# Transposed tiles held in SBUF for the first product, a shorter split of the norms, and set-up work on GpSimd

## The edit

- Six more tiles are multiplied in the first stage: quarter j//2 of chunks 0 to 5. Their f16 parts go to three other buffers (`held`: half of R2, adj_rows, work), stay there, and are multiplied two chunks later, in chunk j+2, when the row sums of that quarter are known (`add_held`, sum in bank 5, on top of what `part_y` has). The tile is still stored to DRAM, for the later products. The product stage now loads and multiplies 14 tiles instead of 20.
- The sum of layer 3, the scaling of two weights, the 24 small operations for the selection matrices, and four more small operations move from VectorE to GpSimd, one after the other as soon as the constants are in; VectorE waits for all of them after chunk 1.
- The split of the norms has four operations instead of seven, with factors made once (`less3`).
- The loops over chunks of the first stage are unrolled on TensorE, ScalarE and VectorE.

```diff
--- before.py
+++ after.py
...
 SHIFT_MAX = 60000.0
+HELD = 3
+HOLDS = NCH - CPQ
 FIRST_RING = 3
...
         neg_half = sb("neg_half", [P, P])
-        frm = adj_rows[0:NB, 0:2 * JD * P].rearrange("b (a i p) -> b a i p", a=2, i=JD)
-        frm_t = adj_rows[0:NB, 2 * JD * P:3 * JD * P].rearrange("b (i p) -> b i p", i=JD)
         fscale = sb("fscale", [P, NB])
...
         qst = sb("qst", [P, 2, HEADS, CH], f16)
+        q_words = qst[:, :, :, :].rearrange("p s h n -> p (s h n)").bitcast(f32)
+        frm = q_words[0:NB, 0:2 * JD * P].rearrange("b (a i p) -> b a i p", a=2, i=JD)
+        frm_t = q_words[0:NB, 2 * JD * P:3 * JD * P].rearrange("b (i p) -> b i p", i=JD)
         sq_h, sq_m = (qst[:, 0, i, :].bitcast(bf16) for i in range(2))
         sq_r = adj_rows[:, 5 * CH:6 * CH]
-        sq_c = adj_rows[:, 6 * CH:7 * CH]
         sq3 = maskb[:, 0, :]
...
         sel3 = sb("sel3", [P, JD])
+        less3 = sb("less3", [P, 2])
         top8 = sb("top8", [P, 2, 8])
...
                 for t in (adj_rows[:, :], R2[:, 0:N], R2[:, N:2 * N])]
+        held = [t.bitcast(f16).rearrange("p (a c n) -> p a c n", a=2, c=TC)
+                for t in (R2[:, 0:N], adj_rows[:, :], work[:, :])]
         part_y = maskb[:, :, :].rearrange("p s n -> p (s n)").bitcast(f32)
...
         part_kept = sem("part_kept")
+        held_used = sem("held_used")
+        held_kept = sem("held_kept")
+        setup = sem("setup")
         x_ready = [sem(f"x_ready{k}") for k in range(6)]
...
-        first_tiles = [(j, q) for j in range(NCH) for q in range(j // 2, TQ)]
-        FIRST_LOADS = len(first_tiles) // TQ
+        def is_held(j, q):
+            return j < HOLDS and q == j // 2
+        def first_quarter(j):
+            return min(j // 2 + 1, RES)
+        def converted(j, q):
+            return held[j % HELD] if is_held(j, q) else tiles16[:, 2 + q % 2]
+        first_tiles = [(j, q) for j in range(NCH) for q in range(first_quarter(j), TQ)]
+        first_loads = [len(first_tiles[q::TQ]) for q in range(TQ)]
         first_uses = [sum(q != RES for u, (j, q) in enumerate(first_tiles) if u % TQ == slot)
...
         N_MADE = 2 + 8 + 1 + HEADS
+        N_SETUP = 5 + 6 * HEADS + 4
...
             sp.wait_ge(rows_summed, NCH * TQ - 1)
-            sp.wait_ge(adjT_out[0], 16)
+            sp.wait_ge(adjT_out[1], 16)
             load_first(0)
...
             sp.wait_ge(rows_summed, NCH * TQ)
-            sp.wait_ge(adjT_out[1], 16)
+            sp.wait_ge(adjT_out[0], 32)
             load_first(1)
...
+            pool.wait_ge(consts_in, N_CONSTS)
+            chain = Count(pool, setup)
+            chain.link(pool.tensor_tensor(frm_t[:, :, :], frm[:, 0, :, :], frm[:, 1, :, :], ALU.mult))
+            chain.link(pool.tensor_tensor(frm_t[:, :, :], frm_t[:, :, :], frm[:, 0, :, :], ALU.mult))
+            chain.link(pool.tensor_tensor(frm_t[:, 0, :], frm_t[:, 0, :], frm_t[:, 1, :], ALU.add))
+            chain.link(pool.tensor_tensor(frm_t[:, 0, :], frm_t[:, 0, :], frm_t[:, 2, :], ALU.add))
+            pool.sem_inc(fs_summed, 1)
+            chain.link(pool.tensor_scalar(w_sb[:, 4:6, :], w_sb[:, 4:6, :], SPLIT, None, ALU.mult))
+            for h in range(HEADS):
+                own = slice(C * h, C * (h + 1))
+                for w, (d0, d1, low) in enumerate(((1, 3, 2), (1, 2, 3))):
+                    for a, d, sign in ((0, d0, -1.0), (0, d1, -1.0), (1, low, 1.0)):
+                        o = C * ((h + d) % 4)
+                        chain.link(pool.tensor_scalar(sel[own, w, h, a, o:o + C], ident[own, own], sign, None,
+                                                      ALU.mult))
+            chain.link(pool.tensor_scalar(bqk_neg[:, :], bqk[:, :], -SPLIT, None, ALU.mult))
+            chain.link(pool.tensor_scalar(bqk[:, :], bqk[:, :], SPLIT, None, ALU.mult))
+            chain.link(pool.tensor_copy(ident16[:, :], ident[:, :]))
+            chain.link(pool.tensor_copy(identb[:, :], ident[:, :]))
+            assert chain.value() == N_SETUP
             def fetch_segments(b):
...
+            def add_held(j):
+                q = j // 2
+                pe.wait_ge(x_ready[K_AGG1], 2 * q + 2)
+                if j >= 1:
+                    pe.wait_ge(held_kept, j)
+                if q > 0:
+                    pe.matmul(bank(5), ident[:, :], part_y[:, j * CH:(j + 1) * CH], start=True, stop=False,
+                              skip_group_check=True)
+                for c in range(TC):
+                    ins = times_block(bank(5), op_A, q * TC + c, held[j % HELD], c, q == 0 and c == 0, c == TC - 1)
+                ins.then_inc(held_used, 1)
             def turn_chunk(j, p, first):
...
                         add_part(j, p, q - 1)
+                    if j >= CPQ and q == (2 if j % 2 == 0 else 0):
+                        add_held(j - CPQ)
                 if p > 0:
...
             pe.transpose(PS[:, 6 * CH:6 * CH + NB], frm_t[:, 0, :], ident[0:NB, 0:NB]).then_inc(fs_turned, 1)
-            for p in range(1, NCH // 2):
-                with pe.Fori(2 * p, 2 * p + 2) as j:
-                    turn_chunk(j, p, False)
+            for j in range(2, NCH):
+                turn_chunk(j, j // 2, False)
             pe.wait_ge(bank_split, NCH * TQ * TC)
+            pe.wait_ge(held_kept, HOLDS)
+            pe.wait_ge(setup, N_SETUP)
...
                     else:
-                        n = FIRST_LOADS + later_loads(k, q) + (0 if is_kept(k, q) else 1)
+                        n = first_loads[q] + later_loads(k, q) + (0 if is_kept(k, q) else 1)
                         pe.wait_ge(tile_in[q], j * 16 + 16 * n)
...
-                    q0 = j // 2 if k == K_AGG1 else 0
+                    q0 = first_quarter(j) if k == K_AGG1 else 0
                     if q0 > 0:
...
                 act.wait_ge(bank_split, t * TC + TC)
-                act.dma_start(adjT[ds(t * P, P), :],
-                              tiles16[:, 2 + q % 2, :, :, :].rearrange("p a c n -> p (a c n)"))\
+                act.dma_start(adjT[ds(t * P, P), :], converted(t // TQ, q).rearrange("p a c n -> p (a c n)"))\
                     .then_inc(adjT_out[q % 2], 16)
...
                     act.wait_ge(part_used, parts_before(j, p))
+                if is_held(j, q) and j >= HELD:
+                    q_was = (j - HELD) // 2
+                    act.wait_ge(held_used, j - HELD + 1)
+                    act.wait_ge(adjT_out[q_was % 2], 16 * (2 * (j - HELD) + q_was // 2 + 1))
                 for c in range(TC):
                     act.wait_ge(bank_turned, j * (TQ * TC) + (q * TC + c + 1))
-                    act.activation(tiles16[:, 2 + q % 2, 0, c, :], bank(c % 4), ACT.Copy, scale=SPLIT)\
+                    act.activation(converted(j, q)[:, 0, c, :], bank(c % 4), ACT.Copy, scale=SPLIT)\
                         .then_inc(bank_copied, 1)
...
                         act.activation(part_y[:, ds(j * CH, CH)], bank(7), ACT.Copy).then_inc(part_kept, 1)
+                    if j >= CPQ and q == (3 if j % 2 == 0 else 1):
+                        act.wait_ge(held_used, j - CPQ + 1)
+                        act.activation(part_y[:, ds((j - CPQ) * CH, CH)], bank(5), ACT.Copy).then_inc(held_kept, 1)
...
             copy_chunk(1, 0, False)
-            for p in range(1, NCH // 2):
-                with act.Fori(2 * p, 2 * p + 2) as j:
-                    copy_chunk(j, p, False)
+            for j in range(2, NCH):
+                copy_chunk(j, j // 2, False)
             store_tile(NCH * TQ - 1, TQ - 1)
             root_degrees(NCH - 1)
+            act.wait_ge(setup, N_SETUP)
...
                     dve.wait_ge(bank_copied, j * (TQ * TC) + (q * TC + c + 1))
-                    dve.scalar_tensor_tensor(tiles16[:, 2 + q % 2, 1, c, :], bank(c % 4), SPLIT,
-                                             tiles16[:, 2 + q % 2, 0, c, :], ALU.mult, ALU.subtract)\
+                    dve.scalar_tensor_tensor(converted(j, q)[:, 1, c, :], bank(c % 4), SPLIT,
+                                             converted(j, q)[:, 0, c, :], ALU.mult, ALU.subtract)\
                         .then_inc(bank_split, 1)
...
             link(dve.tensor_reduce(sel3[:, :], ident[:, :].rearrange("p (r i) -> p i r", r=4)[:, 0:JD, :], X_AX, ALU.add))
+            link(dve.scalar_tensor_tensor(less3[:, 0:1], sel3[:, 1:2], -1.0, sel3[:, 2:3], ALU.mult, ALU.subtract))
+            link(dve.tensor_scalar(less3[:, 1:2], sel3[:, 2:3], -1.0, None, ALU.mult))
             link(dve.max(top8[:, 0, :], ident[:, :]))
...
             next_rows(1)
-            dve.wait_ge(consts_in, N_CONSTS)
-            link(dve.tensor_tensor(frm_t[:, :, :], frm[:, 0, :, :], frm[:, 1, :, :], ALU.mult))
-            link(dve.tensor_tensor(frm_t[:, :, :], frm_t[:, :, :], frm[:, 0, :, :], ALU.mult))
-            link(dve.tensor_tensor(frm_t[:, 0, :], frm_t[:, 0, :], frm_t[:, 1, :], ALU.add))
-            link(dve.tensor_tensor(frm_t[:, 0, :], frm_t[:, 0, :], frm_t[:, 2, :], ALU.add))
-            dve.sem_inc(fs_summed, 1)
```

(29 more changed lines are left out.)

## The computation

```
def _lap_mul(A, x):
    d = 1.0 / jnp.sqrt(jnp.sum(A, axis=-1))
    return d[:, None] * (A @ (d[:, None] * x))
z = _lap_mul(A, x) @ W1 + b1
z = leaky_relu(z, 0.1)
sq = jnp.sum(z * z, axis=-1)
d2 = sq[:, None] + sq[None, :] - 2.0 * (z @ z.T)
...                                  # exp(-sqrt(d2)/2), the 4 nearest of each row kept as S
out = _lap_mul(S + A, x) @ W2 + b2
...                                  # layer 1: attention masked by adj == 0 (Wq, Wk, Wv, Ws, Wb)
...                                  # layer 2: adj @ x twice
scale = jnp.sum(d_list * filt * d_list, axis=0)     # layer 3: adj @ (scale * (adj @ (x @ W)))
```

## The kernel as it stood

| | before |
|---|---|
| median of 3 runs | 2887.03 us (2886.67 to 2887.56) |
| the profiled execution, its own time | 2885.47 us |
| span of the profiled execution | 2883.7 us |
| mean granted TensorE clock | 0.956 |
| PE busy | 2626.5 us (91%) |
| DVE busy | 1819.4 us (63%) |
| ACT busy | 1115.7 us (39%) |
| POOL busy | 1004.1 us (35%) |
| DMA, mean over the span | 229 GB/s |

### Profiler output for the unedited kernel

How to read it: one execution, slowest core, us unless ns; L and a number is a source line. 1 busy time by engine, 2 the same in 40 slices (tenths; PEclk the granted TensorE clock), 3 DMA queues, 4 the chain that set the end, 5 groups by cost and what they waited for, 6 DMA issues and landing times.

```text
span 2883.7 us, 43261 instructions
## 1 busy us (share of the span) xinstructions
PE 2626.5 (91%) x15701; PEld 1335.2 (46%) x15701; DVE 1819.4 (63%) x4062; ACT 1115.7 (39%) x1702; POOL 1004.1 (35%) x1310
## 2 busy tenths in 40 slices
PE   4557799799699898999999999999999999999998
PEld 4455544333244444545454545454544444444444
DVE  7899824799835697878878696969423324520122
ACT  3344410475300264566666656565672002100000
POOL 1000000255477104676667666676771000000000
PEclk7778899899899898999999999999999999999999
DMA  9899996398799621111212111111206979889796
GB/s 344 335 386 381 389 400 260 151 366 323 301 404 405 241 93 62 63 67 63 84 57 86 70 60 70 60 70 66 86 5 272 388 303 380 346 339 389 300 403 288
DMA packets 77795, 659.78 MB, mean 229 GB/s; under 512 B 9872, under 2 KB 18064, under 8 KB 43456
## 3 DMA queue, kind: packets, MB, share of 16 engines
q1 hardware_dynamic: 55808, 572.54, 50.3%
q10 hardware_dynamic: 12992, 71.31, 6.6%
q0 software_dynamic: 8832, 13.81, 1.6%
HBM read 513.97 MB, written 143.65 MB: 228 GB/s over the span
## 4 chain that ended last, share of the span: by engine, by line
PE 69%; DVE 13%; DMA 8%; POOL 4%; issue 4%; ACT 1%; DVEq 0%; ACTq 0%; POOLq 0%
PE PS L712 9%; PE PS L714 9%; PE PS L713 9%; PE PS L1021 8%; PE PS L928 8%; PE PS L999 7%; PE PS L1003 6%; DMA adjT_tiles<-tiles 6%; PE PS L1035 4%; POOL adj_rows L666 3%; DVE work L1554 3%; PE PS L705 2%; DVE near L1654 2%; DMA adj_rows<-scaled_x_rows,near 1%; POOL maskb L684 1%
## 5 line engine op out<-in xcount | busy, mean ns | idle before, releaser
L1654 DVE CUSTOM_DVE_ANT_0 near<-PS,tiles 128x512 bf16<-128x512 f32 x683 | 454.4, 686 | 60.6 <-PE PS L928 59.5
L684 POOL TENSOR_TENSOR work<-work 128x256 f32<-128x256 f32 x512 | 374.3, 769 | 310.4 <-ACT work L1269 159.7
L684 POOL TENSOR_TENSOR maskb<-maskb 128x256 f32<-128x256 f32 x504 | 369.5, 770 | 162.7 <-PE PS L1021 145.6
L712 PE MATMUL PS<-tiles,XA 128*128 128x512 f16 x976 | 376.9, 386 | 40.2 <-DMA tiles<-adjT_tiles 30.4
L1269 ACT ACTIVATE maskb<-PS,zero 128x512 f32<-128x512 f32 x512 | 331.7, 688 | 197.8 <-PE PS L1003 196.1
L928 PE MATMUL PS<-R,qst 128*128 128x512 f16 x1024 | 387.1, 384 | 21.4 <-DVE rs_part L1654 10.6
L1269 ACT ACTIVATE work<-PS,zero 128x512 f32<-128x512 f32 x512 | 330.5, 688 | 192.9 <-PE PS L1003 192.7
L999 PE MATMUL PS<-qst,R 128*128 128x256 f16 x2048 | 393.6, 274 | 4.1 <-ACT work L1269 2.8
L1003 PE MATMUL PS<-identb,tiles 128*128 128x256 bf16 x2048 | 391.9, 273 | 0.0
L713 PE MATMUL PS<-tiles,XA 128*128 128x512 f16 x976 | 375.7, 385 | 0.0
L714 PE MATMUL PS<-tiles,XA 128*128 128x512 f16 x976 | 375.1, 384 | 0.0
(11 more groups left out here) (249 smaller groups left out, 3662.0 us busy)
## 6 DMA issues: line engine op xcount, KB each, us to landing
tiles<-adjT_tiles SPq DMA_DIRECT2D x168, 2048.0 KB, 9.9
tiles<-in_adj_dram SPq DMA_DIRECT2D x34, 2048.0 KB, 10.5
adjT_tiles<-tiles ACTq DMA_DIRECT2D x32, 2048.0 KB, 7.5
key_segments<-tiles SPq DMA_DIRECT2D x32, 2048.0 KB, 6.7
adj_rows<-in_adj_dram SPq DMA_DIRECT2D x29, 2048.0 KB, 7.7
R<-adjT_tiles SPq DMA_DIRECT2D x2, 2048.0 KB, 10.9
query_chunks<-work SPq DMA_DIRECT2D x6, 512.0 KB, 2.6
qst<-query_chunks SPq DMA_DIRECT2D x6, 512.0 KB, 3.3
```

The lines of the kernel that those rows point to most:

```text
L684: pool.tensor_tensor(even[:, pr, part], even[:, pr, part], odd[:, pr, part], ALU.add).then_inc(paired, 1)
L712: pe.matmul(y, x_hi, t_hi, start=start, stop=False, skip_group_check=True)
L1654: dve.tensor_tensor_reduce(out=junk[n % FIRST_RING], in0=first_bank(n), in1=mask_of(b)[:, t * CH:(t + 1) * CH], scale=1.0, scalar=-3.0e38, ...
```

## Timing with the edit

The edit saved 1.1% of the run time.

| | before | after |
|---|---|---|
| median | 2887.3 us (2886.67 to 2888.01, 4 runs) | 2854.86 us (2853.73 to 2856.99, 4 runs) |
| the profiled execution, its own time | 2885.47 us | 2853.73 us |
| its span | 2883.7 us | 2851.9 us |

The ratio is 0.9888 with a 95% interval of 0.9871 to 0.9906: the changed kernel is 32 us faster.

What follows compares the result with a forecast made beforehand. The prediction took DMA to bound the first stage, and TensorE with its round trips the product stage. 30 us less there, 6 less for the set-up and 8 more for extra products made 28 less: 2859 us, range 2843 to 2876.

Steps and rivals of the forecast that it cites:

- What bounds the product stage: Product stage: held by TensorE and its round trips with the other engines; with 14 tiles instead of 20, 30 us less.
- The set-up: First stage: VectorE's block around 101 to 107 us goes to GpSimd, idle there; 6 us less.
- The extra products in the first stage: First stage: six products partly fill TensorE's free time, but delay loads and stores in chunks 4 and 6; 8 us more.
- The shorter split: Product stage: an estimated 2 us off each of the last two chunks, where only VectorE works.
- The way to the other side: First stage: transposes wait behind every extra product, six cost 7 to 8 us each; gives back 45 us, ends at 2896.

## Looking back

### Why the prediction was right

The forecast was 2859 us; measured were 2854.86 us. The main cause of the gain is that six of the 20 tiles are multiplied in the first stage instead of the product stage behind it. With no tile held and all else as changed, the kernel took 2872.2 us, so the held tiles alone are worth 17 us net: 24.5 us in the product stage, less 7.7 us given back in the first stage. The rest is the set-up moved to GpSimd (6 to 7 us by the start times within the first stage) and the shorter split (5.6 us by the steps of the product stage). Behind the product stage another 1.9 us of difference is left between the two profiled executions; that is less than runs of one kernel differ, and no cause was looked for.

The medians are coarser than the traces. Taking back one part at a time cost 17.3 us (tiles), 5.4 us (split) and 3.7 us (set-up), 26.4 of 32.4 us, with ranges of 3 to 5 us. The unrolled loops were not run alone. Without held tiles the first stage, from chunk 0 to chunk 7, was 7.7 us shorter than before the change, and the set-up alone makes 7.1 us of that, so about 0.6 us is left for the unrolling there.

The total came out closer than its terms, and that is luck: in the product stage the misses were 0.5, 1.3, 1.3 and 0.7 us, with both signs.

- **What bounds the product stage.** The forecast put it on TensorE's order and its round trips. That held: with the split of seven operations put back, the single-tile chunks took 0.4 us more and not the 2 us that a stage held by VectorE would show. The chunks had 4, 4, 3, 3, 2, 2, 1, 1 tiles and now have 3, 3, 2, 2, 1, 1, 1, 1. Forecast against measured: 10 and 9.5 us less in chunks 0 and 1, 3 and 1.7 in chunks 2 and 3, 13 and 14.3 in chunks 4 and 5, 0 and 0.7 in chunks 6 and 7, 4 and 4.0 in the last sum and the last split. The sum was 30 and is 30.2 us.
- **Why two tiles became one with such profit.** A tile is 5.2 us, yet chunks 4 and 5 lost 6.4 and 7.9 us. With two tiles the transpose of z stands between them and waits for VectorE's epilogue; with one, the tile's matmuls fill that wait, and a shorter one is left in front of the sum of squares. The timeline of TensorE in chunk 3 of the changed kernel, which still has two tiles, shows the first wait, and the last line, of chunk 4 with one tile, the shorter one (start, us, operation, idle before it):

```profile
443.04 1.05 PE L844 MATMUL PS<-w_sb,work 128*128 128x128 f32 x8
446.60 1.12 PE L850 MATMUL PS<-ident,adj_rows 128*128 128x128 f32 x4 [2.51 <-DVEq L1490]
...
463.55 1.12 PE L856 MATMUL PS<-adj_rows,neg_half 128*128 128x512 f32 x2 [1.40 <-ACTq L1199]
```

 So a two-tile chunk of 16.1 us becomes one of 16.1 - 5.2 - 2.5 + 1.4 = 9.8 us, as measured, and that is the 6.4 us. The other chunk lost 7.9 us because it had taken 17.8 us before, and the clock explains the difference. Windows of chunk 3 of the changed kernel, before, in and behind the wait of 2.5 us:

```profile
436.20:443.00 6.80, 6.80 (x29) 3.04 (x28) 2.62 (x4) 0.60 (x1) 0.00 (x0) 1.00 0.81 306
443.90:446.60 2.70, 0.19 (x2) 0.00 (x1) 2.07 (x3) 0.00 (x0) 0.00 (x0) 0.94 0.86 279
446.60:453.70 7.10, 7.10 (x28) 3.54 (x29) 2.07 (x3) 1.18 (x2) 0.00 (x0) 0.78 0.44 189
```

 The granted clock was 1.00 before the wait, and 0.78 over the 7.1 us behind 2.5 us of idleness, so the tile behind the wait ran partly at the lower of the two levels, 1.2 GHz. It does not always come to that. In chunk 4 of the kernel before, the same four transposes behind the same wait took 0.66 us instead of 1.12:

```profile
475.18 0.66 PE L794 MATMUL PS<-ident,adj_rows 128*128 128x128 f32 x4 [2.52 <-DVEq L1446]
```

 The clock stayed at 1.00 there and the chunk took 16.1 us; behind the same wait in chunk 5 it was 0.77 and the chunk took 17.8 us. The length of the wait alone does not decide it, and what does stays open. In the changed kernel both two-tile chunks met the low clock, and so chunks 2 and 3 gained 1.7 us and not 3. The Trainium skill (TensorE: Matmul & The Clock Gate, "What's actually happening") says that the throttled state is the default and that activity releases it; where the clock fell, it fell behind a wait, and so far the trace agrees.
- **The set-up.** Forecast 6 us less for moving it off VectorE. Between the starts of VectorE's split of x of chunks 0 and 1 it was 6.5 us less than before the change (50.0 to 43.5 us); with the set-up alone back on VectorE that stretch took 49.8 us, 6.3 us more, and up to chunk 7 7.1 us more. GpSimd does it long before VectorE asks for it. The timeline of GpSimd in the changed kernel, its first operation, the 24 small ones, and the last:

```profile
54.43 0.99 POOL L664 TENSOR_TENSOR qst<-qst 32x384 f32<-32x384 f32 x1 [16.98 <-DMA qst<-in_L_gnn_filt_dram]
...
58.71 8.69 POOL L675 TENSOR_SCALAR slots<-ident 32x32 f16<-32x32 f32 x24
...
68.42 0.30 POOL L680 CAST identb<-ident 128x128 bf16<-128x128 f32 x1
```

 It takes 14.3 us there where VectorE took 6 us, but it ends at 68.7 us and VectorE comes to that point at 102 us.
- **The extra products in the first stage.** Forecast 8 us for the six, named as coming from chunks 4 and 6, where two products stand behind the same quarter. Measured 7.7 us: from chunk 0 to chunk 7 the stage took 298.8 us with the held tiles and 291.1 without. With seven of the eight blocks of the two doubled products left out it took 292.2 us, 6.6 less, and the two chunks' steps of 48.5 and 48.3 us became 44.0 and 43.5; the whole kernel took 2846.18 us, 8.7 less, part of which is a two-tile chunk of the product stage at the higher clock. The other four products cost about 1 us together. The list of waits between 200 and 345 us shows how: ScalarE's copies wait for the transposes, once for 11.1 us (us in total, times, longest), first in the changed kernel, then with the doubled products out:

```profile
ACT tiles L1149 <- PE PS L745: 34.3, 23, 11.1
```

```profile
ACT tiles L1151 <- PE PS L745: 25.4, 23, 6.6
```

 A row buffer comes free for the next load when its tile is transposed, and a result is stored when its tile is split. The queue of the loads waited for the transposes for up to 14.8 us in this window, and for up to 10.6 us with the doubled products out. DMA needs 10.8 us for a tile (43.2 us for four); two products and the transposes' own 5 us make 15 us. So DMA runs out of work, as two windows of the changed kernel show, at the doubled product of chunk 4 and at that of chunk 6:

```profile
231.00:235.00 4.00, 3.81 (x29) 2.85 (x28) 1.64 (x3) 2.27 (x5) 0.00 (x0) 1.00 0.01 3
...
319.80:326.30 6.50, 6.32 (x40) 3.83 (x37) 1.37 (x3) 2.00 (x4) 0.00 (x0) 1.00 0.41 170
```

 DMA did nearly nothing for 4.0 us and was free for 59% of another 6.5, while TensorE was busy almost throughout: 7.8 us in all. That lies between the 6.6 us that the stage and the 9.3 us that the two steps took longer than without the doubled products. With one product the same sum is 10 us and fits into 10.8. Whether a third buffer would carry two was not run.
- **The shorter split.** Forecast: only the last two steps shrink, as VectorE is alone there. Putting the three operations back cost 4.0 us in the last two steps and 0.4 us in each of the four single-tile chunks. The 0.4 us were not in the forecast's sum, which had nothing for the split in single-tile chunks. With seven operations TensorE waits for VectorE in front of the transposes of z there and starts them 6.4 us behind the start of the product with the weights; with four it does not wait, and it is 6.1 us.
- **The way to the other side** was that all six products would cost 7 to 8 us each, 45 us in all. It did not come about: they cost 7.7 us together, four of them about 1 us.

Between 200 and 345 us the transfers moved 388 GB/s with the doubled products out. The Trainium skill (DMA: Bandwidth & Descriptors, "Where 436 GB/s comes from") puts the HBM side at about 358 GB/s for one core, half of what two cores share, and says that this side binds for transfers between HBM and SBUF. With one core running, this trace does not agree, and the measurement decides.

### What to carry to other kernels

Work moved into a stage held by another resource is free only slot by slot: look at each tile period for its idle time. Six products cost 7.7 us here and nearly all of it came from the two that shared a slot with another. What leaves the later stage is worth more than its own duration where the rest then fills a round trip: chunks that fell from two tiles to one lost 6.4 and 7.9 us for 5.2 us of matmuls (1.7 us of the 7.9 came from the lower clock). An engine that is slow and idle is the right place for set-up work, if it starts early enough.

### What the runs showed of the hardware that I had not expected

- Reads alone ran faster than the mix of reads and writes: 423 GB/s between 400 and 430 us, when the product stage loads tiles and nothing is stored, against 388 GB/s in the first stage (200 to 345 us, most of the doubled products left out), with DMA as busy in both.

```profile
400.00:430.00 30.00, 27.48 (x132) 13.96 (x131) 9.90 (x15) 2.68 (x5) 0.00 (x0) 0.99 1.01 423
```

- The 24 operations on 32 x 32 elements took 362 ns each on GpSimd (8.69 us), each waiting for the one before, and 105 ns each on VectorE (2.51 us), issued without such waits. So the ratio is not one of the engines alone. VectorE, in the kernel before:

```profile
103.64 2.51 DVE L1392 TENSOR_SCALAR slots<-ident 32x32 f16<-32x32 f32 x24
```

- TensorE was idle for only 2.5 us before a transpose in the middle of the product stage, and part of the next 7.1 us ran at the lower clock (0.78). Behind the same wait elsewhere it stayed at 1.00.
- TensorE's mean granted clock over 200 to 345 us was 0.92 with the held tiles, where it was busy for 119 us, and 0.85 without any, where it was busy for 104 us. Without any:

```profile
200.00:345.00 145.00, 104.44 (x592) 73.78 (x591) 129.67 (x137) 61.91 (x113) 0.00 (x0) 0.85 0.98 382
```
